# A graph kernel on one core: tensor product in two chunks of 128 columns, convolution with an unsummed vector part

## The chip, the cores and the metric

The kernel runs on one core of one Trainium2 chip. The metric is the device time of one execution in microseconds; lower is better. The engines are PE (TensorE), DVE (VectorE), ACT (ScalarE), POOL (GpSimd) and SP (SyncE, which issues most of the transfers).

## What is computed

Four graph layers run over 12,500 nodes of 32 features and 200,000 edges, sorted by destination. Each layer normalises the node rows, takes the rows of the edges' sources, forms a message per edge and adds up the messages of each destination. The layers are three rounds of plain propagation, a tensor product, attention, and a convolution with weights per edge. The two that the change touches are these:

```python
# L1: tensor product; feats: 8 scalars and 8 vectors of the source, sh: 1 + 3 + 5 edge values
for idx, (le, ln, lo) in enumerate(COMBOS):            # six combinations
    base = jnp.einsum('ijk,ei,emj->emk', CG[le, ln, lo], sh[le], feats[ln])
    msg[lo] = msg[lo] + jnp.einsum('io,eik->eok', W[idx], base)
agg = segment_sum(msg, tgt, num_segments=N)

# L3: convolution; w: four 8 x 8 matrices per edge from an MLP of its features
m0 = ALPHA * (einsum('ei,eio->eo', s_e * sh0, w_000) + C110 * einsum('eim,em,eio->eo', v_e, sh1, w_110))
m1 = ALPHA * (einsum('ei,em,eio->eom', s_e, sh1, w_011) + einsum('eim,eio->eom', v_e * sh0, w_101))
out0, out1 = segment_sum(m0, dst, n), segment_sum(m1, dst, n)     # plus a self term per node
```

All of it is in fp32.

## The kernel before

Edges are worked in groups of 384: 128 partitions times T = 3. There are S = 522 groups, in NI = 87 turns of U = 6 (attention takes NIA = 58 turns of 9). A pass walks all groups once per sweep; the destinations of a group lie within a window of W = 64 nodes, and one sweep is enough for these inputs. So the passes stand in this order: three propagation passes (they also run the MLP that makes the per-edge weights and stores them in the table `tab_w`), the tensor product, attention, the convolution. Between passes the accumulated node rows are turned back and normalised.

Within a pass each engine runs its own loop, and semaphores count groups. `back(here, before, u, k)` gives the group that lies k behind the current one, so every stage has a fixed lag.

- POOL issues three indirect transfers per group (`gather`, L1048), one per T, each fetching 128 rows of 32 floats by index. A buffer holds six groups; `gather` waits until the slot of the group six before is free.
- ACT makes the one-hot matrix of the destinations (`make_onehot`): three squares (L1085) and a relu (L1090).
- DVE forms the messages. In the tensor product (`multiply`, L541) it is one product of 9 x 32 = 288 columns for each of the three T, 864 elements. In the convolution it is a chain: `cv_products` (L803 for the scalar part, three times L808 for the vector part), `cv_source` (L786), `cv_sums` (L816, adds eights of 1152 elements), `cv_source_dots` (L794), `cv_scale` (L822). `add_window` (L450) adds a finished window into the accumulator `acc`. In the convolution the window's column in `acc` comes from `lagging_columns`, which loads six registers at the head of a turn (L432); in the tensor product each addition loads its own.
- PE multiplies messages and one-hots into PSUM (L1446 in the convolution, 72 rows). In the tensor product (L1340) the 288 columns are three chunks of 96, nine matmuls per group, that appear as 18 records. ACT copies the result to SBUF (L1138) and PE folds it with `w_fold` to 32 rows (L1330, 6 records).
- SP loads the indices of the next turn by halves (`next_indices`), and for each group the edge values `sh` and, in the convolution, 768 weights per edge row (`w_in`).

In the convolution the order on ACT is one-hot, then wait for the gathered rows, then a copy (L1228) and three scalings by `sh` (L1230) into `source`; on DVE, per group, the products of the group before, the source of this one, the sums, the dots, the scaling, then the addition of the group four behind. The final stage folds `acc` with `cv_fold` and adds the self term (L1464, L1466), and DVE adds it to the node rows (L847).

## Time and profile before

| | us |
|---|---|
| median of the 2 runs shown | 13040.15 (13035.8 to 13044.49) |
| the profiled execution | 13014.94, of it 13013.1 from the first to the last instruction |
| busy: PE, DVE, ACT, POOL | 7629.6, 5104.6, 5397.7, 9040.3 |
| mean granted TensorE clock | 0.905 of full speed |

The profile is of one execution. A busy share over the whole span mixes six passes with different limits, so the rows below are cut by pass. Times in a timeline are counted from the first instruction. In a row of grouped instructions the first number after the bar is the busy time in us, the second the mean duration of one in ns, and after the second bar stands the idle time of the engine ahead of them with what ended it.

### The profile page before, as it was taken

The numbers are of one execution on the slowest core, as the hardware profiler recorded it, in microseconds if no ns is written. First come the engines' busy times: TensorE is split into PE (matmuls) and PEld (weight loads), VectorE is DVE, ScalarE is ACT, GpSimd is POOL, SyncE is SP. The second block draws the span as 40 slices with busy tenths as digits, with TensorE's granted clock in tenths as the row PEclk, the third lists the DMA queues.
The fourth block names the chain that finished last, engine by engine and source line by source line (L and its number), as shares of the span: only waits on it lengthen the run. The fifth ranks groups of instructions, "written<-read, shape, count | busy, mean of one in ns | idle before, by whom it ended". The sixth has DMA issues, their size and how long they took to land.

```text
span 13013.1 us, 215818 instructions
## 1 busy us (share of the span) xinstructions
PE 7629.6 (59%) x36858; PEld 5704.2 (44%) x36858; DVE 5104.6 (39%) x13242; ACT 5397.7 (41%) x18359; POOL 9040.3 (69%) x9404
## 2 busy tenths in 40 slices
PE   4666666666666666665999999755555542222225
PEld 2333334333334333334999999644444431111114
DVE  2111111111111111112333333466666668888884
ACT  3333332333333333332333333265665544444442
POOL 6777775777776777775777777377777747666673
PEclk9999999999999999999999999999999975555555
DMA  2222222333332222221111111244444424444442
GB/s 58 53 53 53 53 53 46 53 53 53 53 53 47 53 53 53 53 53 42 17 17 17 17 16 17 54 108 106 106 106 105 106 66 105 105 107 105 105 106 56
DMA packets 1580345, 825.74 MB, mean 63 GB/s; under 512 B 1037408, under 2 KB 1483974, under 8 KB 1579269
## 3 DMA queue, kind: packets, MB, share of 16 engines
q1 hardware_dynamic: 1279621, 593.61, 18.5%
q0 software_dynamic: 300672, 231.52, 11.6%
q8 instruction: 23, 0.38, 0.0%
q14 instruction: 29, 0.24, 0.0%
HBM read 598.58 MB, written 225.35 MB: 63 GB/s over the span
## 4 chain that ended last, share of the span: by engine, by line
POOL 27%; issue 22%; DVE 19%; PE 16%; DMA 7%; DVEq 5%; ACT 2%; POOLq 1%; ACTq 0%; SPq 0%
POOL rows L1048 27%; PE psum L1277 5%; DMA rows<-tab,idx 5%; DVE msg L816 4%; DVE arena L808 4%; PE psum L1298 3%; PE psum L1268 3%; PE psum L1252 2%; DVEq L432 2%; DMA rows<-tab_tp,idx 2%; DVE arena L656 1%; PE psum L1390 1%; DVEq L439 1%; DVE score L647 1%; DVE arena L633 1%
## 5 line engine op out<-in xcount | busy, mean ns | idle before, releaser
L1048 POOL DMA_INDIRECT rows<-tab,idx x4698 | 4437.9, 945 | 1608.8 <-issue 1515.2
L1085 ACT ACTIVATE dist<-iota,rel 128x64 f32<-128x64 f32 (+1 forms) x9396 | 2647.6, 345 | 426.8 <-DVE off L414 236.4
L1298 PE MATMUL psum<-onehot,rows 128*33 128x64 f32 x9396 | 1324.9, 312 | 2301.8 <-DMA rows<-tab,idx 1407.4
L1298 PEld LDWEIGHTS psum<-onehot,rows 128*33 128x33 f32 x9396 | 959.8, 167 | 3172.4 <-issue 3047.4
L1048 POOL DMA_INDIRECT rows<-tab_cv,idx x1566 | 1549.3, 989 | 813.1 <-issue 377.5
L1048 POOL DMA_INDIRECT arena<-tab_kv,idx x1566 | 1482.2, 946 | 791.7 <-issue 484.7
L450 DVE TENSOR_TENSOR acc<-acc,psum 33x64 f32 (+2 forms) x2610 | 555.4, 213 | 3705.5 <-PE psum L1298 3686.5
L1048 POOL DMA_INDIRECT rows<-tab_tp,idx x1566 | 1566.7, 1000 | 576.1 <-issue 440.1
L1090 ACT ACTIVATE onehot<-dist,one 128x192 f32<-128x192 f32 (+1 forms) x3132 | 1507.2, 481 | 756.3 <-PE psum L1446 446.1
L1340 PE MATMUL psum<-onehot,arena 128*96 128x64 f32 x9396 | 1641.0, 371 | 79.3 <-DVE arena L541 78.2
L1112 ACT ACTIVATE arena<-psum,b 64x384 f32<-64x384 f32 x522 | 300.6, 576 | 3248.6 <-PE psum L1268 3248.6
L1340 PEld LDWEIGHTS psum<-onehot,arena 128*96 128x96 f32 x9396 | 1543.3, 278 | 172.9 <-issue 132.2
L1446 PE MATMUL psum<-onehot,msg 128*72 128x64 f32 x3132 | 512.3, 336 | 1759.2 <-DVE acc L450 1586.6
L1277 PE MATMUL psum<-w,arena 65*128 65x256 f32 x3132 | 1528.8, 661 | 0.0
L1446 PEld LDWEIGHTS psum<-onehot,msg 128*72 128x72 f32 x3132 | 414.7, 233 | 1856.8 <-DVE acc L450 1675.7
L541 DVE TENSOR_TENSOR arena<-rows,sh 128x864 f32<-128x864 f32 x522 | 561.9, 1076 | 1398.5 <-DMA rows<-tab_tp,idx 1344.4
L1277 PEld LDWEIGHTS psum<-w,arena 65*128 65x128 f32 x3132 | 965.2, 328 | 274.7 <-issue 87.1
L497 DVE COPY arena<-psum 128x768 f32<-128x768 f32 x522 | 500.0, 958 | 1333.9 <-PE psum L1277 1333.9
L1268 PE MATMUL psum<-arena,w 32*64 32x384 f32 x1044 | 802.0, 869 | 73.8 <-DMA arena<-in_feat 46.2
L1408 PE MATMUL psum<-msg,onehot 128*128 128x41 f32 x3132 | 750.0, 408 | 1.6 <-DVE msg L678 1.0
L1408 PEld LDWEIGHTS psum<-msg,onehot 128*128 128x128 f32 x3132 | 722.2, 331 | 20.6 <-DVE acc L708 1.1
L816 DVE TENSOR_REDUCE msg<-arena 128x144 f32<-128x1152 f32 x522 | 702.9, 1347 | 0.0
(193 smaller groups left out, 7200.9 us busy)
## 6 DMA issues: line engine op xcount, KB each, us to landing
tab_w<-arena SPq DMA_DIRECT2D x522, 384.0 KB
arena<-tab_w SPq DMA_DIRECT2D x522, 384.0 KB, 3.2
arena<-tab_dst SPq DMA_DIRECT2D x522, 192.0 KB
rows<-tab,idx POOLq DMA_INDIRECT x4698
arena<-in_feat SPq DMA_DIRECT2D x522, 48.0 KB
rows<-tab_tp,idx POOLq DMA_INDIRECT x1566, 2.4
arena<-tab_kv,idx POOLq DMA_INDIRECT x1566
rows<-tab_cv,idx POOLq DMA_INDIRECT x1566
```

Source lines behind the costliest of these rows:

```text
L450: V.tensor_tensor(window, window, psum[0:k, bank + u % 2, 0:W], ALU.add).then_inc(p["agg_free"], 1)
L541: V.tensor_tensor(prod[:, u % 2, :, :].rearrange("p t (j f) -> p t j f", j=SHK), rows[:, u, :, 0:D].unsqueeze(2).to_broadcast([P, T, SHK, D]),
L816: V.tensor_reduce(cv_msg[:, u, :, 0:48], products.rearrange("p t (q i) -> p t q i", i=DH), AX, ALU.add).then_inc(cv["prod_step"], 1)
L1048: pool.indirect_dma_start(into[:, u, j, 0:width], None, source[:, :], bass.IndirectOffsetOnAxis(ap=idx[:, u, j:j + 1], axis=0)).then_inc(p ...
L1085: ins = A.activation(dist[:, j * width:(j + 1) * width], iota[:, 0:width], ACT.Square, bias=rel[:, bass.ds(it * ring + u, 1), j])
L1090: A.activation(into, dist[:, 0:T * width].rearrange("p (t n) -> p t n", t=T), ACT.Relu, bias=one[:, 0:1], scale=-1.0).then_inc(p["onehot_s ...
L1268: M.matmul(psum[0:MLP, 2 + 5 * (u // C), 0:ST], w1[:, :], feat[:, u:u + C, :].rearrange("p a e -> p (a e)"), start=True, stop=True).then_i ...
L1277: ins = M.matmul(psum[:, 3 + 2 * (u // C) + a // 2, a % 2 * 256:(a % 2 + 1) * 256], hidden[:, u + a, :], w2[:, :], start=True, stop=True)
L1298: ins = M.matmul(psum[0:D + 1, u % 2, 0:W], rows[:, u, j, 0:D + 1], onehot[:, u, j, :], start=(j == 0), stop=(j == T - 1))
L1340: ins = M.matmul(psum[0:96, s % 2, c * W:(c + 1) * W], prod[:, s % 2, j, c * 96:(c + 1) * 96], onehot[:, s, j, :], start=(j == 0), stop=(j ...
L1408: ins = M.matmul(psum[:, 5 + r, 0:ATM], at_onehot[:, r, j, :], at_msg[:, u, j, :], start=(j == 0), stop=(j == T - 1))
L1446: ins = M.matmul(psum[0:CVM, 5 + s % 2, 0:W], cv_msg[:, s, j, :], onehot[:, s, j, :], start=(j == 0), stop=(j == T - 1))
```

## The change

In the tensor product the 288 columns become 4 x 32 (all features for the first four edge values) and 5 x 24 (only the vector features for the other five), 248 columns, padded to 256: two chunks of 128 instead of three of 96. PE has 12 records and 4 for the fold. DVE forms them with two products of 384 and 360 elements. The product buffer has three slots instead of two, the scatter, the copy, the fold and the addition each run one group later, and on ACT the fold copy stands ahead of the one-hot.

In the convolution the vector part is no longer summed over the eight inputs by DVE. Its 192 products per T go straight into the message, which has 240 columns padded to 256; the sum over inputs is part of a fold matmul, as in the tensor product. For that the fold moves from the final stage into the pass: scatter in two chunks (12 records), copy by ACT, fold by PE (4 records), addition of 32 rows. ACT no longer scales 32 values per T, but writes the vectors scaled and repeated eight times (192 values per T), so DVE needs one product of 576 where there were three of 192, and its reduction has 576 elements instead of 1152. The gathered rows land directly in `source`, and one short DVE product scales the scalars. The gather and the weights load now wait for the vector products of the group six before (`prod_step`) and not for its message. The addition lags by five groups. `lagging_columns` is used in both passes, now without bounds checks. The attention pass computes and waits as before; only how its slot condition is handed to `gather` is written in another way.

```diff
-CVM = 72
+CVM = 240
+CVP = 256
...
                 _, found = nc.values_load_multi_w_load_instructions(
-                    column[0:1, bass.ds(at_first, n)], engines=[mybir.EngineType.DVE], min_val=0, max_val=largest)
+                    column[0:1, bass.ds(at_first, n)], engines=[mybir.EngineType.DVE], min_val=0, max_val=largest,
+                    skip_runtime_bounds_check_because="the columns are clamped to the accumulator where they are written")
...
-                dve.wait_ge(tp["scattered"], g - 1 + U)
-                V.tensor_tensor(prod[:, u % 2, :, :].rearrange("p t (j f) -> p t j f", j=SHK),
-                                rows[:, u, :, 0:D].unsqueeze(2).to_broadcast([P, T, SHK, D]),
-                                sh[:, u, :, :].unsqueeze(3).to_broadcast([P, T, SHK, D]),
+                dve.wait_ge(tp["scattered"], g - 2 + U)
+                V.tensor_tensor(prod[:, u % C, :, 0:P].rearrange("p t (j f) -> p t j f", j=4),
+                                rows[:, u, :, 0:D].unsqueeze(2).to_broadcast([P, T, 4, D]),
+                                sh[:, u, :, 0:4].unsqueeze(3).to_broadcast([P, T, 4, D]), ALU.mult)
+                V.tensor_tensor(prod[:, u % C, :, P:248].rearrange("p t (j f) -> p t j f", j=5),
+                                rows[:, u, :, DH:D].unsqueeze(2).to_broadcast([P, T, 5, D - DH]),
+                                sh[:, u, :, 4:SHK].unsqueeze(3).to_broadcast([P, T, 5, D - DH]),
                                 ALU.mult).then_inc(tp["prod_ready"], 1)
...
+                V.tensor_tensor(source[:, u, :, DH:2 * DH], source[:, u, :, 2 * DH:3 * DH],
+                                sh[:, u, :, 0:1].to_broadcast([P, T, DH]), ALU.mult)
...
-                for m in range(3):
-                    ins = V.tensor_tensor(
-                        products[:, :, 192 + 64 * m:256 + 64 * m].rearrange("p t (o i) -> p t o i", o=DH),
-                        w[:, :, 192:256].rearrange("p t (o i) -> p t o i", o=DH),
-                        source[:, u, :, 24 + m:48:3].unsqueeze(2).to_broadcast([P, T, DH, DH]), ALU.mult)
-                ins.then_inc(cv["prod_step"], 1)
+            def cv_vector_products(itg, it, u):
+
+                g, r = number(itg, u), u % C
+                dve.wait_ge(cv["scattered"], g + 1 + U - C)
+                V.tensor_tensor(cv_msg[:, r, :, 0:192].rearrange("p t (m x) -> p t m x", m=3),
+                                w_in[:, u, :, 192:256].unsqueeze(2).to_broadcast([P, T, 3, 64]),
+                                vectors[:, r, :, :].rearrange("p t (m x) -> p t m x", m=3),
+                                ALU.mult).then_inc(cv["prod_step"], 1)
...
-                    now, last, fourth = (back(here, before, u, k) for k in (0, 1, 4))
+                    now, last, fifth = (back(here, before, u, k) for k in (0, 1, 5))
                     if last:
-                        cv_products(*last)
+                        cv_scalar_products(*last)
                     if now:
                         cv_source(*now)
                     if last:
-                        cv_sums(*last)
+                        cv_vector_products(*last)
                     if now:
                         cv_source_dots(*now)
                     if last:
+                        cv_sums(*last)
+                    if fifth:
+                        add_window(cv, D, "folded", 2, 3, *fifth, columns[u])
+                    if last:
                         cv_scale(*last)
-                    if fourth:
-                        add_window(cv, CVM, "scattered", U, 5, *fourth, columns[u])
...
+                        sp.wait_ge(cv["prod_step"], 3 * number(a[0], u) + 2)
+                        sp.dma_start(w_in[:, u, :, :], tab_w[bass.ds(s, 1)].rearrange("a p t k -> (a p) t k")
+                                     ).then_inc(cv["edge_loaded"][u], 16)
...
-            gather(cv, tab_cv, D, rows, "msg_ready")
+            gather(cv, tab_cv, D, source[:, :, :, 16:48], lambda itg, u: (cv["prod_step"], 3 * number(itg, u) + 2))
...
+                    if a := back(here, before, u, 3):
+                        g, s = number(a[0], a[2]), a[2]
+                        act.wait_ge(cv["scattered"], g + 1 + U)
+                        act.wait_ge(cv["folded"], g + 1)
+                        A.activation(cv_fold_in[:, s % 2, :], psum[:, 5 + s % 2, 0:2 * W], ACT.Copy
+                                     ).then_inc(cv["fold_copied"], 1)
...
+                        act.wait_ge(cv["prod_step"], 3 * g + 2 + 3 * (U - C))
                         for j in range(T):
-                            ins = A.activation(source[:, s, j, 16:48], rows[:, s, j, 0:D], ACT.Copy,
-                                               scale=sh[:, s, j, 0:1])
+                            ins = A.activation(vectors[:, s % C, j, :].rearrange("p (m o i) -> p m o i", m=3, o=DH),
+                                               source[:, s, j, 24:48].rearrange("p (i m) -> p m i", m=3).unsqueeze(2)
+                                               .to_broadcast([P, 3, DH, DH]), ACT.Copy, scale=sh[:, s, j, 0:1])
                         ins.then_inc(cv["scaled"], 1)
+                        make_onehot(cv, *a, U, 0, W, onehot[:, u, :, :])
...
-                        for c in range(3):
+                        for c in range(2):
                             for j in range(T):
-                                ins = M.matmul(psum[0:96, s % 2, c * W:(c + 1) * W],
-                                               prod[:, s % 2, j, c * 96:(c + 1) * 96],
+                                ins = M.matmul(psum[:, s % 2, c * W:(c + 1) * W], prod[:, s % C, j, c * P:(c + 1) * P],
                                                onehot[:, s, j, :], start=(j == 0), stop=(j == T - 1))
```

## Rows read from the trace of the kernel before

**Rows 1.** Windows, by pass: length, busy us (count) of PE, PEld, DVE, ACT, POOL; PEclk, DMA share, GB/s

```profile
4111.00:6068.00 1957.00, 1178.81 (x4512) 688.78 (x4512) 287.48 (x701) 748.77 (x2262) 1478.53 (x1566) 1.00 0.24 53
6166.00:8211.00 2045.00, 2009.87 (x12487) 1855.71 (x12488) 645.47 (x1042) 789.38 (x2608) 1566.69 (x1566) 1.00 0.14 17
8392.00:10484.00 2092.00, 1044.30 (x5670) 911.56 (x5670) 1424.67 (x4992) 1243.72 (x4626) 1482.20 (x1566) 1.00 0.45 106
10633.00:12847.00 2214.00, 506.72 (x3096) 409.97 (x3096) 1870.74 (x4658) 1049.02 (x4172) 1549.27 (x1566) 0.50 0.46 106
12870.00:13013.00 143.00, 137.22 (x490) 113.01 (x489) 7.14 (x25) 14.46 (x25) 0.00 (x0) 0.50 0.03 12
```

**Rows 2.** The gather's line, by pass: duration ns min/median/max, first and last start us

```profile
L1048 POOL DMA_INDIRECT rows<-tab,idx x1566: 940/944/2131, 4111.6 to 6066.2; - x196
...
L1048 POOL DMA_INDIRECT rows<-tab_tp,idx x1566: 940/944/1830, 6166.3 to 8209.0; - x196
...
L1048 POOL DMA_INDIRECT rows<-tab_cv,idx x1566: 938/944/1530, 10633.7 to 12845.3; - x196
```

**Rows 3.** Groups of instructions in the tensor product's pass, 6166 to 8211 us

```profile
L1048 POOL DMA_INDIRECT rows<-tab_tp,idx x1566 | 1566.7, 1000 | 576.1 <-issue 440.1 <-DVEq L534 99.2 <-DMA idx<-in_src 18.9
...
L541 DVE TENSOR_TENSOR arena<-rows,sh 128x864 f32<-128x864 f32 x521 | 560.8, 1076 | 1394.1 <-DMA rows<-tab_tp,idx 1340.0 <-PE psum L1340 54.0
```

**Rows 4.** Timeline of the tensor product: start us, us, engine, instruction, [idle before]

```profile
7003.68 3.14 PE L1340 MATMUL psum<-onehot,arena 128*96 128x64 f32 x18
...
7020.77 1.10 DVE L541 TENSOR_TENSOR arena<-rows,sh 128x864 f32<-128x864 f32 x1 [2.53 <-DMA rows<-tab_tp,idx]
7020.78 0.94 POOL L1048 DMA_INDIRECT rows<-tab_tp,idx  x1 [0.30 <-issue]
...
7024.48 1.06 DVE L541 TENSOR_TENSOR arena<-rows,sh 128x864 f32<-128x864 f32 x1 [2.39 <-DMA rows<-tab_tp,idx]
7024.52 1.83 POOL L1048 DMA_INDIRECT rows<-tab_tp,idx  x1 [0.30 <-issue]
```

**Rows 5.** Groups of instructions in the convolution's pass, 10633 to 12847 us

```profile
L1048 POOL DMA_INDIRECT rows<-tab_cv,idx x1566 | 1549.3, 989 | 813.1 <-issue 377.5 <-DVE msg L822 161.5 <-DVEq L779 149.9
L816 DVE TENSOR_REDUCE msg<-arena 128x144 f32<-128x1152 f32 x517 | 696.2, 1347 | 0.0
L808 DVE TENSOR_TENSOR arena<-arena 128x192 f32<-128x192 f32 x1553 | 553.3, 413 | 0.0
...
L803 DVE TENSOR_TENSOR arena<-arena 128x576 f32<-128x576 f32 x518 | 392.8, 758 | 326.6 <-issue 292.3 <-ACT arena L1230 3.7 <-DVE msg L822 0.4
...
L1090 ACT ACTIVATE onehot<-dist,one 128x192 f32<-128x192 f32 x522 | 237.7, 455 | 478.2 <-PE psum L1446 446.1
...
L450 DVE TENSOR_TENSOR acc<-acc,psum 72x64 f32 x514 | 112.1, 218 | 9.5
```

**Rows 6.** Timeline of the convolution, near its end

```profile
12836.36 0.94 POOL L1048 DMA_INDIRECT rows<-tab_cv,idx  x1 [0.30 <-issue]
...
12839.44 0.22 ACT L1228 ACTIVATE arena<-rows 128x24 f32<-128x24 f32 x1 [1.45 <-DMA rows<-tab_cv,idx]
...
12842.12 0.98 PE L1446 MATMUL psum<-onehot,msg 128*72 128x64 f32 x6 [5.87 <-DVE acc L450]
12842.14 0.76 DVE L803 TENSOR_TENSOR arena<-arena 128x576 f32<-128x576 f32 x1
12842.55 1.16 POOL L1048 DMA_INDIRECT rows<-tab_cv,idx  x1 [1.35 <-DVE msg L822]
...
12845.88 0.76 DVE L803 TENSOR_TENSOR arena<-arena 128x576 f32<-128x576 f32 x1
```

**Rows 7.** The chain that ended last, between two turns of the convolution: start us, us

```profile
12017.33 0.82 DVEq L432
...
12019.85 0.10 DVEq L799
```

**Rows 8.** The same chain in the attention pass, ten column loads without bounds checks

```profile
9005.43 1.06 DVEq L439
```

More of the change, by code:

```diff
@@ L261, in sems @@
             p = {k: sem(f"{name}_{k}") for k in
-                 ("window_step", "table_ready", "onehot_step", "scattered", "done", "post_ready") + more}
+                 ("window_step", "onehot_step", "scattered", "post_ready") + more}
             p["idx_loaded"] = [sem(f"{name}_idx_loaded{h}") for h in range(slots // C)]
@@ L531, in _ @@
             marks["tp"] = node.n
+            dve.wait_ge(dst_stored, 32)
+            step(V.memset(prod[:, :, :, 248:256], 0.0))
             before_pass(D)
@@ L549, in tp_turn @@
                         multiply(*a)
-                    if a := back(here, before, u, 3):
-                        add_window(tp, D, "folded", 2, 2, *a)
+                    if a := back(here, before, u, 4):
+                        add_window(tp, D, "folded", 2, 2, *a, columns[u])
             windowed(tp, tp_turn)
@@ L776, in _ @@
             marks["cv"] = node.n
-            before_pass(CVM)
-            for name, r in (("agg_free", 2), ("msg_ready", U), ("source_step", 1)):
+            step(V.memset(cv_msg[:, :, :, CVM:CVP], 0.0))
+            before_pass(D)
+            for name, r in (("agg_free", 2), ("msg_ready", U), ("source_step", 1), ("prod_step", 3 * U)):
                 dve.sem_inc(cv[name], r)
@@ L827, in cv_turn @@
             def cv_turn(here, before):
-                columns = lagging_columns(here, before, off, 4, U, NP)
+                columns = lagging_columns(here, before, off, 5, U, NP)
                 for u in range(U):
-                    now, last, fourth = (back(here, before, u, k) for k in (0, 1, 4))
+                    now, last, fifth = (back(here, before, u, k) for k in (0, 1, 5))
                     if last:
-                        cv_products(*last)
+                        cv_scalar_products(*last)
                     if now:
@@ L1035, in _, with gather @@
             n_sweeps = pool.value_load(n_sweeps_i[0:1, 0:1], min_val=1, max_val=NP // W)
-            def gather(p, source, width, into, slot_free, done=0, ring=U, n=NI, sweeps_of=n_sweeps, free_at_once=1):
+            def gather(p, source, width, into, slot_free, done=0, ring=U, n=NI, sweeps_of=n_sweeps):
                 with pool.Fori(0, sweeps_of) as sweep:
@@ L1241, in _ @@
             pe.wait_ge(loaded, 16 * len(loads))
-            M.matmul(psum[0:96, 0, 0:48], sel8[:, :], w_l1[:, :, :].rearrange("i k o -> i (k o)"),
-                     start=True, stop=True)
-            M.matmul(psum[0:D, 1, 0:16], sel8[:, 0:D], si[:, :, :].rearrange("i k o -> i (k o)"),
+            for c in range(2):
+                M.matmul(psum[:, 0, 64 * c:64 * c + 48], sel8[:, c, :], w_l1[:, :, :].rearrange("i k o -> i (k o)"),
+                         start=True, stop=True)
+            M.matmul(psum[0:D, 1, 0:16], sel8[:, 0, 0:D], si[:, :, :].rearrange("i k o -> i (k o)"),
                      start=True, stop=True).then_inc(spread_w, 1)
@@ L1324, in tp_turn @@
                 for u in range(U):
-                    if a := back(here, before, u, 2):
+                    if a := back(here, before, u, 3):
                         g, s = number(a[0], a[2]), a[2]
@@ L1328, in tp_turn @@
                         pe.wait_ge(tp["agg_free"], g + 1)
-                        for c in range(3):
+                        for c in range(2):
                             ins = M.matmul(psum[0:D, 2 + s % 2, 0:W], w_fold[:, c, :],
-                                           fold_in[:, s % 2, c * W:(c + 1) * W], start=(c == 0), stop=(c == 2))
+                                           fold_in[:, s % 2, c * W:(c + 1) * W], start=(c == 0), stop=(c == 1))
                         ins.then_inc(tp["folded"], 1)
-                    if a := back(here, before, u, 0):
+                    if a := back(here, before, u, 1):
                         g, s = number(a[0], a[2]), a[2]
@@ L1531, in _coupling @@
         si[8 + m:D:3, 1, 8 + m::3] = 8 ** -0.5
-    sel = np.zeros((8, 96), np.float32)
-    for r in range(96):
+    sel = np.zeros((8, 2, P), np.float32)
+    for r in range(P):
         f = r % D
-        sel[f if f < 8 else (f - 8) // 3, r] = 1.0
+        sel[f if f < 8 else (f - 8) // 3, 0, r] = 1.0
+    for r in range(120):
+        sel[r % 24 // 3, 1, r] = 1.0
     return cg, si, sel
```

156 lines of the change are left out of this document (84 added, 72 removed).

## Prediction

> **What bounds the kernel now.** I read the windows first, cut by pass, because the page's shares are a mean over stages with different limits [rows 1]. Each of the passes shown handles 522 groups of 384 edges, and each starts three gathers per group on POOL, 1566 in all. In the third propagation pass POOL is busy for 1478 of 1957 us, and its first and last gather start 4111.6 and 6066.2 [rows 2]. With the last one's 0.94 us that is 1955.5 us, or 3.746 us a group: three gathers of 0.944 us and 0.30 us of issue after each. No other engine is as full there. This is the floor that the gathers set, and I measure both changed passes against it.
>
> The tensor product's gathers run from 6166.3 to 8209.0 [rows 2], a pass of 2043.7 us, 88 over the floor. PE is busy for 2010 of 2045 us [rows 1], so it looks like the bound, but POOL's own line says otherwise. The median gather is still 0.944 us and the mean is 1.000 [rows 2, 3]; 1566 times the difference is 88 us, the whole excess. The timeline shows what a long gather is [rows 4]. VectorE's product (L541) starts at 7020.77, the gather at 7020.78, and it takes 0.94. The next product starts at 7024.48, the gather 0.04 later, and it takes 1.83. So a gather that starts just behind this product waits for nearly all of it. About 0.87 us each makes some 100 such gathers. PE's own work, 2010 us or 3.85 a group [rows 1], is a second limit just below the 3.915 us that POOL takes.
>
> The convolution's gathers run from 10633.7 to 12845.3 [rows 2], 2212.5 us, 257 over the floor. There POOL idles for 161.5 us on the last VectorE instruction of a message (L822), and VectorE's largest lines never wait [rows 5]. VectorE repeats every 3.74 us (12842.14 to 12845.88) [rows 6]. At the end of a turn of six groups the chain shows 2.52 us in which it loads window columns, 12017.33 to 12019.85 [rows 7]. Six steps of 3.7 and these make 24.7 us; the pass has 25.4 (2212.5 / 87 turns), so 0.7 more goes at the turn. So VectorE bounds the convolution. It is also where PE runs at the half granted clock, 0.50 [rows 1].
>
> **The change, part by part.** *Tensor product, PE.* 18 records of 96 columns become 12 of 128, and 6 fold records become 4. The 18 take 3.14 us [rows 4], about 0.16 each, in proportion 0.213 for 128 columns. 12 x 0.213 plus 4 x 0.11 and the two hand-overs of about 0.25 make 3.5 us against 3.85. This alone moves nothing but the limit, which falls behind POOL's 3.75. *Tensor product, VectorE.* The 864-element product becomes one of 384 and one of 360. The length goes from 1.076 for 864 [rows 3] to 0.758 for 576 [rows 5], 1.1 ns an element, so 384 elements take about 0.55. Rows arrive as before, so gathers start behind the first product as often as now, 100 times. Each then waits for the first part only: 0.87 less 0.5 is 0.36 us. 100 x 0.36 = 36, rounded to 38 over the floor: 1993 us, **50 us less**. Ends: 0 less if the second product holds the same gather too, 88 less if none is held. The column loads now stand together ahead of the turn; VectorE idles for 1394 of 2045 us there [rows 3] and hides them. The fold copy is put ahead of the one-hots on ACT and the scatter one group later on PE: deeper pipelining, covered by the same slack, a few us once at the end.
>
> *Convolution, VectorE.* Removed: three products of 192 (3 x 0.413) and half of the reduction over 1152 elements (1.347) [rows 5]. Added: one product of 576 (0.758), one of 24 elements (at most 0.22, the nearest row being the 64-wide addition). The durations before add up to 4.24 us in a step of 3.7, so 0.5 overlap. After: 0.76 + 0.76 + 0.67 + 5 small ones of 0.22 = 3.3, less 0.45, is 2.85 us. The column loads are issued without bounds checks. The attention loop does ten such loads in 1.06 us once [rows 8], so I take 1.1 for 2.52. A turn: 6 x 2.85 + 1.1 + 0.7 = 18.9 us against POOL's 22.5. VectorE stops being the bound, even if I am off by 15%.
>
> *Convolution, ACT.* Out go a copy of 24 elements and three scalings of 32, in come three scalings of 192 and the fold copy. In the tensor product squares, one-hot and a larger fold copy take 789 us, 1.5 a group [rows 1]. A scaling of 192 elements is priced as the one-hot of 192, 0.455 [rows 5], three in 1.4 us. That is 2.9 us a group, under 3.75. *PE*: 6 records become 16. Six of 72 columns take 0.98 us at the half clock [rows 6], 0.12 each after the first, the same per column as 0.16 for 96 at the full clock. So 12 x 0.213 and 4 x 0.12 and the hand-overs make 3.5 at either level, just under POOL. *SyncE*: a weights load now waits only for the vector products of the group six before, the sh load behind it for that group's message; the gathers wait for those vector products too. Behind them in the queue stand the index loads. All of that is done some four groups ahead of its use once VectorE keeps up, so the 161.5 us wait on L822 goes. The cover is four groups, some 15 us; without it each would cost its landing time.
>
> *What is late next: the gathers themselves.* A gather that starts at 12842.55, inside the 576-element product of 12842.14, takes 1.16 instead of 0.94; its undisturbed part begins 0.13 us before the product ends [rows 6]. The changed loop has two such products per group. Lower bound: the convolution's gathers average 0.989 now [rows 5], 0.045 over the median, 70 us in the pass. Upper bound, if starts fall evenly over a group of 3.9 us: 3 gathers x 2 products x 0.6^2 / (2 x 3.9) = 0.28 us a group, 145 us. By order of events: a group's rows are seen 2.1 us after its third gather ends (12837.30 to 12839.44) [rows 6], so the next third gather starts 0.7 us behind VectorE's vector chain, inside the vector product that runs from 0.3 to 1.0; the other two mostly miss. That gives 0.2 to 0.3. I take 0.22 a group, 115 us. The pass is then 1955 + 115 = 2070, **142 us less** (ends: 257 less with no hold, 70 less by a third over the even spread). VectorE's tail behind the last gather (12846.2 to the final stage at about 12870 [rows 1]) shrinks to some 13 us, **11 less**. The final stage has the same records; a full clock entering it could give up to 38 us (490 records in 143 us are 0.29 each against 0.213), I take none.
>
> *Rule of the skill against this change.* [Rows 4] show a gather held by a VectorE product whose inputs are both in SBUF. The Trainium skill, SBUF — State Buffer, "Who interferes with whom", says that such an instruction contends with a GpSimd instruction that reads SBUF and that whoever comes first keeps the shared ports to the end; the trace agrees. Were each of the two long products to hold one gather for its whole 0.76 us, by that rule the convolution would lose 790 us against the floor instead of 115, and the kernel would end near 13,510.
>
> **Sum.** 50 + 142 + 11 = 203 us off the profiled execution's 13013.1 us span (13014.9 in all): 12,812. The median of the runs shown is 13040.15, 25 above it; off that it is **12,837 us**, 1.6% faster.
>
> **Rivals.** (a) *Ports stay free.* In the attention pass VectorE is busy for 1425 of 2092 us [rows 1], yet POOL's 1482.2 us for 1566 gathers are 0.946 each. If the phases miss, the passes lose 30 us in all: 88 + 257 - 30 + 11 = 326 less, 12,714. Against it: 0.989 in rows 5. (b) *ACT becomes the bound.* The three scalings read with a stride of three and repeat each value; if they took 0.9 instead of 0.455 each, ACT had 4.2 us a group, the convolution gained nothing: 12,990. It begins to count from 0.75 each. No row has this access. (c) *Slower: port holding locks in.* Each long product of the convolution catches one gather almost from its start: 2 x 0.6 us x 522 = 626 over the floor, pass 2581, 369 more, the tensor product unchanged: 13,400. The pass loses from 0.49 us a group, the kernel is 2% slower from 1.1. For it: the landing of rows ties VectorE's start to the gathers. Against: a delayed gather moves the next landing away. (d) *VectorE stays the bound.* If the two long products and the waits between them stretch the step to 3.6, a turn has 23.5 us, 4.0 us a group with some holding: 12,900.
>
> **How the numbers follow.** Forecast 0.58, its own range 12,740 to 12,930; (a) 0.24; (b) 0.07; (c) 0.05; (d) 0.06. About 2% is what a measurement of this kernel can tell from no change; that is 261 us, under 12,779. Faster: (a) and a tenth of the forecast, 0.30. Slower: (c), 0.05. Same: 0.65. Leaving out (c), most of (b) and the outer part of (a), the range is 12,720 to 12,960.
>
> **What would show it.** Right: the tensor product's gather pass near 1993 us with PE's share down to about 0.9 and long gathers of 1.3 instead of 1.8 us; the convolution's pass near 2070 us, VectorE idle on rows arriving, the mean gather about 1.02 with holds behind the two 576-element products, POOL no longer waiting on messages. Wrong: gathers waiting on VectorE or ACT, scalings over 0.75 us, a mean gather at 0.95 (a) or above 1.15 (c).

## The result and the profile after

The changed kernel takes 12843.17 us (12842.85 to 12843.5), against 13040.15 before: ratio 0.9845, interval 0.9821 to 0.9869. The prediction was 12,837. The profiled execution of after has 12841.0 us from first to last instruction, 172 less than before's 13013.1. Before's profiled execution lies 25 us below the median of its runs (13014.94 against 13040.15); after's is one of its two runs and lies at the median.

| from trace, us | before | after | predicted |
|---|---|---|---|
| three propagation passes | 1957.7, 1955.6, 1955.5 | 1961.2, 1958.6, 1959.2 | no change |
| tensor product's gathers | 2043.6 | 1997.4 | 1993 |
| attention's gathers | 2091.3 | 2093.4 | no change |
| convolution's gathers | 2212.5 | 2105.9 | 2070 |
| last gather to the final stage | 23.7 | 14.9 | 13 |
| final stage | 143 | 120 | 143 |

The windows of after: third propagation pass, tensor product, convolution, final stage. Columns as in [rows 1].

```profile
4118.00:6078.00 1960.00, 1178.74 (x4512) 688.40 (x4512) 287.77 (x701) 748.81 (x2262) 1482.06 (x1566) 1.00 0.24 53
6177.00:8175.00 1998.00, 1749.51 (x8321) 1576.00 (x8321) 595.38 (x1561) 777.47 (x2608) 1520.26 (x1566) 1.00 0.15 17
10600.00:12707.00 2107.00, 1736.20 (x8301) 1573.46 (x8301) 1462.18 (x4163) 1461.33 (x4166) 1628.77 (x1566) 0.50 0.48 112
12722.00:12841.00 119.00, 113.15 (x486) 98.88 (x484) 7.14 (x25) 14.42 (x25) 0.00 (x0) 0.50 0.03 14
```

Against [rows 1], PE falls from 2010 to 1750 us in the tensor product and rises from 507 to 1736 in the convolution. VectorE falls from 1871 to 1462 in the convolution. There POOL grows from 1549 to 1629 us for the same 1566 gathers.

The groups of after that answer to [rows 3] (the first two lines) and [rows 5]:

```profile
L1068 POOL DMA_INDIRECT rows<-tab_tp,idx x1566 | 1520.3, 971 | 576.4 <-issue 451.8 <-DVEq L541 99.3 <-DVE arena L551 21.3
L548 DVE TENSOR_TENSOR arena<-rows,sh 128x384 f32<-128x384 f32 x521 | 299.4, 575 | 1401.0 <-DMA rows<-tab_tp,idx 1401.0
...
L1068 POOL DMA_INDIRECT msg<-tab_cv,idx x1566 | 1628.8, 1040 | 627.2 <-issue 425.9 <-DVEq L791 150.1 <-DVE arena L826 18.6
L1256 ACT ACTIVATE arena<-msg,sh 128x192 f32<-128x192 f32 x1563 | 753.2, 546 | 560.3 <-DMA msg<-tab_cv,idx 548.5 <-DVE arena L817 11.3
L817 DVE TENSOR_TENSOR arena<-arena,msg 128x576 f32<-128x576 f32 x521 | 399.5, 767 | 205.1 <-issue 177.1 <-ACT arena L1256 0.9
L826 DVE TENSOR_TENSOR arena<-arena 128x576 f32<-128x576 f32 x520 | 391.1, 752 | 0.0
L798 DVE TENSOR_TENSOR msg<-msg,sh 128x24 f32<-128x24 f32 x521 | 95.7, 184 | 439.0 <-DMA msg<-tab_cv,idx 438.7
```

The 161.5 us in which POOL waited for a message [rows 5] are gone (18.6 remain, on L826). VectorE and ACT now idle on rows arriving, 439 and 549 us: the gathers set the pace. But they are slower ones: their mean went from 989 to 1040 ns. The timeline of after shows why, first in the tensor product, then in the convolution:

```profile
7017.73 0.56 DVE L548 TENSOR_TENSOR arena<-rows,sh 128x384 f32<-128x384 f32 x1 [2.49 <-DMA rows<-tab_tp,idx]
7017.83 1.27 POOL L1068 DMA_INDIRECT rows<-tab_tp,idx  x1 [0.30 <-issue]
...
12698.07 0.76 DVE L817 TENSOR_TENSOR arena<-arena,msg 128x576 f32<-128x576 f32 x1
12698.43 1.22 POOL L1068 DMA_INDIRECT msg<-tab_cv,idx  x1 [0.30 <-issue]
...
12699.95 0.96 POOL L1068 DMA_INDIRECT msg<-tab_cv,idx  x1 [0.30 <-issue]
12700.01 0.75 DVE L826 TENSOR_TENSOR arena<-arena 128x576 f32<-128x576 f32 x1
12701.21 0.94 POOL L1068 DMA_INDIRECT msg<-tab_cv,idx  x1 [0.30 <-issue]
```

The gathers that start 0.10 us behind L548 and 0.36 behind L817 are held to about 0.13 us before the product's end; the one at 12699.95, ahead of L826, is not. In after's convolution 301 gathers are held behind the start of L817 and lose 90 us, 131 behind that of L826 and lose 55: 145 of the 150 us that the pass is over the floor. The sum (L833), as long with 0.74 us but with one input, holds none, though 326 gathers start inside it.

### The profile page after: what moved, and what is told of

It reads as the page before. It is cut to its first block, busy times and chain, and to the rows that moved or that the text cites. A ratio compares the mean times of both kernels' runs of the same rounds, so it can differ in the third digit from the quotient of the medians.

```text
span 12841.0 us, 219138 instructions
## 1 busy us (share of the span) xinstructions
PE 8580.1 (67%) x37904; PEld 6576.7 (51%) x37904; DVE 4638.1 (36%) x13246; ACT 5800.2 (45%) x18359; POOL 9086.5 (71%) x9404
## 3 DMA queue, kind: packets, MB, share of 16 engines
q1 hardware_dynamic: 1279713, 593.61, 18.6%
## 4 chain that ended last, share of the span: by engine, by line
POOL 35%; issue 23%; PE 15%; DMA 10%; DVE 10%; DVEq 3%; ACT 2%; POOLq 1%; ACTq 0%; SPq 0%
POOL rows L1068 29%; POOL msg L1068 6%; PE psum L1307 5%; DMA rows<-tab,idx 4%; DMA msg<-tab_cv,idx 4%; PE psum L1328 3%; PE psum L1298 3%; PE psum L1282 2%; DVE arena L667 1%; DMA rows<-tab_tp,idx 1%; PE psum L1419 1%; DVEq L444 1%; DMA idx<-in_src 1%; DVE score L658 1%; DVE arena L644 1%
## 5 line engine op out<-in xcount | busy, mean ns | idle before, releaser
L1068 POOL DMA_INDIRECT rows<-tab,idx x4698 | 4447.6, 947 | 1608.8 <-issue 1526.5
L1068 POOL DMA_INDIRECT msg<-tab_cv,idx x1566 | 1628.8, 1040 | 627.2 <-issue 425.9
L1068 POOL DMA_INDIRECT arena<-tab_kv,idx x1566 | 1485.7, 949 | 789.9 <-issue 483.6
L1068 POOL DMA_INDIRECT rows<-tab_tp,idx x1566 | 1520.3, 971 | 576.4 <-issue 451.8
L455 DVE TENSOR_TENSOR acc<-acc,psum 33x64 f32 (+1 forms) x2610 | 544.7, 209 | 3693.7 <-PE psum L1328 3685.5
L1477 PE MATMUL psum<-onehot,arena 128*128 128x64 f32 x6264 | 1472.6, 425 | 410.0 <-ACT dist L1106 353.1
L1477 PEld LDWEIGHTS psum<-onehot,arena 128*128 128x128 f32 x6264 | 1375.7, 330 | 512.4 <-issue 511.4
L1370 PE MATMUL psum<-onehot,arena 128*128 128x64 f32 x6264 | 1474.0, 426 | 52.6 <-DVE arena L551 52.6
L1370 PEld LDWEIGHTS psum<-onehot,arena 128*128 128x128 f32 x6264 | 1375.8, 330 | 141.7 <-issue 139.1
L1256 ACT ACTIVATE arena<-msg,sh 128x192 f32<-128x192 f32 x1566 | 754.6, 546 | 563.3 <-DMA msg<-tab_cv,idx 551.5
L548 DVE TENSOR_TENSOR arena<-rows,sh 128x384 f32<-128x384 f32 x522 | 299.9, 575 | 1405.4 <-DMA rows<-tab_tp,idx 1405.4
```

The source lines that it names most:

```text
L455: V.tensor_tensor(window, window, psum[0:k, bank + u % 2, 0:W], ALU.add).then_inc(p["agg_free"], 1)
L1068: pool.indirect_dma_start(into[:, u, j, 0:width], None, source[:, :], bass.IndirectOffsetOnAxis(ap=idx[:, u, j:j + 1], axis=0)).then_inc(p ...
L1256: ins = A.activation(vectors[:, s % C, j, :].rearrange("p (m o i) -> p m o i", m=3, o=DH), source[:, s, j, 24:48].rearrange("p (i m) -> p ...
L1370: ins = M.matmul(psum[:, s % 2, c * W:(c + 1) * W], prod[:, s % C, j, c * P:(c + 1) * P], onehot[:, s, j, :], start=(j == 0), stop=(j == T ...
L1477: ins = M.matmul(psum[:, 5 + s % 2, c * W:(c + 1) * W], cv_msg[:, s % C, j, c * P:(c + 1) * P], onehot[:, s, j, :], start=(j == 0), stop=( ...
```

## The experiments

**The theory.** Each of the two changed passes lasts the gathers' floor of 1955.5 us plus what VectorE's products with both inputs in SBUF hold back. **Rivals:** another engine or the chain is the bound; any long VectorE instruction holds gathers; the gain comes from one line (the bounds checks), not from the new products. All of them ran beside runs of the kernel before on chips where that took 13,084 to 13,091 us.

**e1, the loads without bounds checks alone.**

```diff
                     column[0:1, bass.ds(at_first, n)], engines=[mybir.EngineType.DVE], min_val=0, max_val=largest,
+                    skip_runtime_bounds_check_because="...")
```

> The kernel before with one line of the change alone: the six window columns of a convolution turn are loaded without bounds checks; products, scalings and pipeline are those of before. My theory (VectorE bounds the convolution before, and the gathers bound it afterwards): the 2.52 us that the loads of a turn take fall to 1.1, the turn goes from 25.4 to about 24.0 us, the pass from 2212.5 to about 2090, and the kernel loses about 120 us: 12,920. VectorE stays the bound, POOL still idles on the last VectorE instruction of a message. If so, this line by itself carries most of what the whole convolution part carries (107 us in its pass), and the rest of that part is taken back by the gathers. Rival one (the loads overlap other work): under 30 us off, 13,010 or more, and the gain came from the reshaped products. Rival two (the gathers bound the convolution even before): the same little.

Measured: 12944.56 us, before 13084.17, ratio 0.9892 (0.9876 to 0.9909); convolution pass 2069.7. Its chain at a turn and its groups:

```profile
11911.06 0.81 DVEq L432
...
11911.91 0.10 DVEq L800
```

```profile
L1049 POOL DMA_INDIRECT rows<-tab_cv,idx x1566 | 1546.5, 988 | 673.5 <-issue 406.8 <-DVEq L780 150.3 <-DMA idx<-in_src 67.4
L817 DVE TENSOR_REDUCE msg<-arena 128x144 f32<-128x1152 f32 x517 | 694.8, 1344 | 0.0
```

The loads end 0.85 us after L432's start, where it was 2.52 [rows 7]; 1.67 us less in each of 87 turns is 145. VectorE is still the bound here (its sum never waits, L817 has 0.0 idle), but the pass fell by 143 us, 20 more than expected. In this pass the one line gives more than the whole restructured convolution, whose pass is 2106.

**e2, the tensor product's part alone** (the two products, two chunks, later folds; each addition loads its own column).

> The kernel before with the tensor product's part of the change alone (two chunks of 128, two products on VectorE, the fold one group later), each addition loading its own window column; the convolution is untouched. My theory (a gather that starts behind the first product waits for that product only): the pass goes from 2043.6 to about 1997, the long gathers from 1.8 to 1.3 us, the total is 46 to 50 us lower: 12,993. Rival (TensorE's work was the limit in this pass, and gathers merely waited with it): PE falls from 3.85 to about 3.4 us a group and the pass to the floor of 1956, 88 us lower: 12,952. Rival two (part of the 46 us in the combined kernel came from the column loads standing together ahead of the turn): under 25 us off, above 13,015.

Measured: 13008.31 us, ratio 0.9942 (0.9925 to 0.9958); pass 2024.6. Neither number fits: 76 us less, not 46 to 50, yet the pass is not at the floor. e4 shows that on this chip the kernel before has a longer pass too, 2113.3 us.

**e4, the kernel before on the same chip.**

> The kernel before, looked at on the chip that runs e1 to e3. In the changed kernel's trace the untouched propagation passes are 3 us longer than before and the median gather 947 ns instead of 944. If that is a difference between chips or runs, this look has untouched passes that differ from 1955.5 and 1957.7 us by as much, and the kernels of e1 to e3 show the same gather as this one, whatever they change. If the change causes it (moved code, moved buffers), this look has 944 ns and 1955.5 us and e2 or e3 has 947 ns beside it on the same chip.

Measured: 13083.5 us, one run. The gather's line in the tensor product's pass, first e4, then e2:

```profile
L1048 POOL DMA_INDIRECT rows<-tab_tp,idx x1566 | 1636.3, 1045 | 575.7 <-issue 440.4 <-DVEq L534 98.8 <-DMA idx<-in_src 21.3
```

```profile
L1054 POOL DMA_INDIRECT rows<-tab_tp,idx x1566 | 1547.7, 988 | 575.9 <-issue 452.2 <-DVEq L537 99.0 <-DVE arena L547 22.2
```

In [rows 3] the same kernel had a mean of 1000 ns and a pass of 2043.6; here it has 1045 and 2113.3. The untouched propagation passes are 1957.7, 1955.7 and 1955.6, as before. What differs is the count: 188 held gathers instead of 105, at 0.84 us each in both. In e2 it is 201 at 0.35: the pass is 89 us below e4's, and 16 us of that are lost again in e2's attention pass and convolution. In e4 the product starts some 25 ns earlier against the gathers (in the median 281 ns behind the end of the gather before it, 305 in before), and [rows 4] show how thin the line is: 0.01 us behind the product's start a gather goes through, 0.04 behind it is held. In before's trace all 105 held gathers start 46 ns or more behind it, and 156 that start up to 45 ns behind it go through. The changed product follows the same order: 107 held at a median of 313 ns (after), 160 at 296 (e12), 201 at 279 (e2). So the price of one hold is firm and the count is not. What shifts the product by these 20 to 30 ns isn't shown. The 3 us per propagation pass in after's trace are no part of the change either: they are absent in e12.

**e3, the convolution's part alone.**

> The kernel before with the convolution's part of the change alone (products, scalings, two chunks of 128, gathers straight into the source tile, columns loaded without bounds checks); the tensor product is untouched. My theory (the parts are additive, since they lie in different passes): convolution pass 2212.5 to about 2106, VectorE's tail 9 us and the final stage 23 us shorter, together about 139 us: 12,901. Rival (the clock that the convolution runs at, or what enters it, depends on the tensor product's part): the pass differs from 2106 by over 15 us or its granted clock from 0.50, and the total of e2 and e3 misses the 197 us of the combined kernel by over 20 us.

Measured: 12956.73 us, ratio 0.9904 (0.9887 to 0.992); pass 2109.8, from the last gather to the end 134.8 us (before 166.9), granted clock of the pass 0.50. The spans of e4, e2 and e3 give 73 + 128 = 201 us; e12, the whole change, has 239 less than e4. The 38 between them lie in held gathers, whose number differs in each run, and 7 us in the attention pass of e2; the parts add up within that.

**e5, every long product with one input in PSUM.** ACT copies the edge values of the tensor product to a bank and writes its scaled vectors there, VectorE writes the 24 source scalars there. Same arithmetic. To make room in PSUM the scaled vectors have two slots instead of three and the convolution's fold one bank instead of two, which leaves the other engines less slack, not more.

```diff
+                edge = psum[:, 4 + u % 2, 0:T * SHK].rearrange("p (t k) -> p t k", t=T)
-        vectors = part(LN + 7488, C * T * 192).rearrange("p (r t k) -> p r t k", r=C, t=T)
+        vectors = psum[:, 0:4, :].rearrange("p (r b) n -> p r (b n)", r=2)[:, :, 0:960].rearrange("p r (t k) -> p r t k", t=T)[:, :, :, 0:192]
+        scalar_in = psum[:, 7, 0:2 * T * 24].rearrange("p (r t k) -> p r t k", r=2, t=T)
```

> The changed kernel with the same arithmetic, but each long VectorE product has one of its two inputs in PSUM: the tensor product's edge attributes are copied there by ACT (one copy of 27 elements a group more), the convolution's scaled vectors are written there by ACT, and its 24 source scalars by VectorE (one more copy of 24 elements). What the change computes is unchanged. Theory one (a gather is held only by a VectorE product that reads both inputs from SBUF): the gathers' mean falls from 0.971 and 1.040 to 0.947 to 0.96, the tensor product's pass from 1997 to about 1965, the convolution's from 2106 to about 1970, and the total by 150 to 175 us to about 12,680. Rival one (any long VectorE instruction that touches SBUF holds a gather): the means and the passes stay, total 12,840 or a little more for the added copies. Rival two (with the holds gone another engine bounds the pass, ACT with PSUM writes or VectorE with one more instruction): mean gather 0.95 but POOL idle on a VectorE or ACT line, passes at 2000 to 2100, total 12,700 to 12,800.

Measured: 12641.48 us, before 13089.72, ratio 0.9656 (0.964 to 0.9672). Windows (tensor product, convolution), the gather's line in each, and a stretch of the convolution:

```profile
6166.00:8122.00 1956.00, 1748.67 (x8317) 1575.21 (x8317) 581.34 (x1562) 826.76 (x3129) 1479.02 (x1566) 1.00 0.14 17
...
10547.00:12504.00 1957.00, 1731.23 (x8293) 1571.92 (x8294) 1498.01 (x4683) 1475.61 (x4164) 1480.01 (x1566) 0.50 0.52 120
...
L1071 POOL DMA_INDIRECT rows<-tab_tp,idx x1566 | 1479.4, 945 | 575.7 <-issue 452.5
L1071 POOL DMA_INDIRECT msg<-tab_cv,idx x1566 | 1480.5, 945 | 627.8 <-issue 444.0
...
11500.91 0.76 DVE L820 TENSOR_TENSOR arena<-arena,psum 128x576 f32<-128x576 f32 x1
11501.18 0.94 POOL L1071 DMA_INDIRECT msg<-tab_cv,idx  x1 [0.30 <-issue]
```

The product is as long as before (0.76) and the gather starts 0.27 us inside it, where L1068 took 1.22 in the row of after above. Now it takes 0.94. In the convolution 527 gathers start inside one of the two long products, and the longest of them takes 0.96 us. Both passes stand at the floor, 1956.3 and 1957.4, and one gather in each exceeds 1.1 us; the expectation had left 9 and 14 us over it. VectorE and ACT work longer here than in after (1498 and 1476 us in the convolution, 1462 and 1461 in after). So neither their load nor the chain was the bound. This version is 448 us below the kernel before on its chip; the changed one is 234 below the kernel before on the chip of e12.

By the Trainium skill, SBUF — State Buffer, "Who interferes with whom", a VectorE instruction with at most one SBUF input, outside the perf modes that take two ports, does not contend with GpSimd. e5 agrees with its 0.94 us.

**e6 and e7, one long VectorE instruction done twice**, the first time into a tile that nobody reads: the scalar product (two SBUF inputs) or the sum (one).

```diff
+                V.tensor_tensor(again[:, :, :].rearrange("p t (o q) -> p t o q", o=DH),
+                                w_in[:, u, :, 0:192].rearrange("p t (o q) -> p t o q", o=DH),
+                                source[:, u, :, 0:24].unsqueeze(2).to_broadcast([P, T, DH, 24]), ALU.mult)
```

```diff
+                V.tensor_reduce(rows[:, 0, :, 0:24], products[:, :, :].rearrange("p t (q i) -> p t q i", i=DH),
+                                AX, ALU.add)
```

> The changed kernel with the convolution's scalar product (576 elements, both inputs in SBUF, about 0.77 us) done twice a group, the first time into a tile that nobody reads. Output as before. VectorE's busy time rises from 2.8 to 3.57 us a group, still under the 4.03 us a group that the pass has. Theory one (ports): one more product of the same kind holds gathers as the first does; the two it has hold 0.28 us a group now, so the third adds 0.1 to 0.2 us a group, 50 to 100 us, and the gathers' mean rises from 1.040 to 1.07 to 1.11: 12,890 to 12,940. Rival (the pass is bound by the chain of VectorE and ACT steps and not by holds): 0.77 us more a group, 400 us, with the gather's mean at 1.04 and POOL idle on VectorE: 13,240. Rival two (VectorE's load plays no part at all): 12,843. It is to be read beside the doubled sum, which adds as much VectorE time.

> The changed kernel with the convolution's sum over 576 elements (one input, in SBUF, about 0.74 us) done twice a group, the first time into a tile that nobody reads. Output as before. It adds the same VectorE time as the doubled product. Theory one (only products with two inputs in SBUF hold gathers): the gathers' mean stays near 1.040, the pass within 20 us of 2106, the total within 20 us of 12,843. Rival one (any long VectorE instruction holds a gather): the same 50 to 100 us more as in the doubled product, gather mean 1.07 to 1.11. Rival two (chain or VectorE bound): about 400 us more, POOL idle on VectorE.

Measured: 12881.88 us (ratio 0.984, 0.9824 to 0.9857) with the product, 12834.51 (0.9801, 0.9785 to 0.9818) with the sum. The gather's line in e6 and in e7:

```profile
L1072 POOL DMA_INDIRECT msg<-tab_cv,idx x1566 | 1667.9, 1065 | 627.1 <-issue 415.1 <-DVEq L792 150.1 <-DVE arena L837 35.4
```

```profile
L1070 POOL DMA_INDIRECT msg<-tab_cv,idx x1566 | 1619.1, 1034 | 627.7 <-issue 419.6 <-DVEq L791 150.8 <-DVE arena L826 26.8
```

Both make VectorE busy for some 320 us more (1795 and 1778 instead of 1462). The sum costs nothing (pass 2096), the product 40 us (pass 2145), in holds. In e7's convolution 557 gathers start inside one of the two sums, and none of them takes over 0.954 us; in before's, 732 start inside the sum of 1.35 us (L816), and none takes over 0.953. So length and load of VectorE are not what holds a gather; two SBUF inputs are. The size was below the 50 to 100 us expected: the holds of the two old products moved with the new one, and in e7 they moved without costing (234 gathers behind the vector product, 42 behind the scalar one).

**e8, 72 rows again in the final stage.**

```diff
-                        ins = M.matmul(here, acc[0:D, 4 * (c - 1) + j:NP:NB], ident[0:D, 0:D],
+                        ins = M.matmul(here, acc[0:72, 4 * (c - 1) + j:NP:NB], ident[0:72, 0:D],
```

> The changed kernel with the second matmul of the final stage over 72 partitions again, as in the kernel before, instead of 32; the 40 added rows are zero, the output is unchanged. The final stage took 143 us before and takes 120 now. Theory one (the 72 rows of weights cost it: records after such a load stand 327 and 264 ns apart in the trace of before, 245 now): the stage returns to about 143 us and the total rises by 23 us to 12,866. Rival (the shorter stage comes from something else, such as the order in which banks or copies come free, or the clock): it stays at 120 us and the total at 12,843.

Measured: 12867.89 us, ratio 0.9831 (0.9814 to 0.9847).

```profile
12717.00:12860.00 143.00, 137.32 (x490) 113.22 (x490) 7.14 (x25) 14.44 (x25) 0.00 (x0) 0.50 0.03 12
```

The stage is back at 143 us for 490 records, [rows 1] to 0.1 us, at the same granted clock. From the last gather to the end it is 158.0 us instead of 135. So the shorter stage comes from the row count of that matmul. A fold of 72 rows alternates there with a matmul of 32. Whether 72 costs by itself or the alternation does wasn't tried.

**e9 and e10, only one of the convolution's two long products freed.**

> The changed kernel, the tensor product untouched; of the convolution's two long products only the vector product has an input in PSUM (ACT writes the scaled vectors there). In the changed kernel's trace 131 gathers that start behind the vector product are held for 55 us in all, and 301 behind the scalar product for 90. Theory one, holds add up: the 55 us go, the 90 stay, pass 2106 to about 2050, total 12,790. Theory two, holds move: a gather that is no longer held comes earlier and meets the other product instead, as in the doubled sum, where the shares swapped (234 behind the vector product, 42 behind the scalar one) and the total hardly moved; then the pass stays between 2080 and 2120. If neither product's hold mattered (against the freed kernel's result), both this and the next stay at 2106.

> The changed kernel, the tensor product untouched; of the convolution's two long products only the scalar product has an input in PSUM (VectorE writes the 24 source scalars there, one copy more). Theory one, holds add up: the 90 us behind it go, pass 2106 to about 2016, total 12,755. Theory two, holds move to the vector product: at most all 521 groups meet it near its start, 0.6 us each, so the pass could lie anywhere from 1960 up to 2260; I expect 2050 to 2100 and a count behind the vector product well above 131.

Measured: 12784.55 us (ratio 0.9763, 0.9747 to 0.9779) and 12748.01 (0.9738, 0.9721 to 0.9754); passes 2044.3 and 2007.8, expected by theory one 2050 and 2016. The gather's line in e9 and e10:

```profile
L1068 POOL DMA_INDIRECT msg<-tab_cv,idx x1566 | 1567.4, 1001 | 627.0 <-issue 441.3 <-DVEq L791 150.1 <-DVE arena L826 17.1
```

```profile
L1070 POOL DMA_INDIRECT msg<-tab_cv,idx x1566 | 1530.9, 978 | 627.7 <-issue 428.1 <-DVEq L792 150.8 <-DVE arena L835 32.6
```

In e9 258 gathers are held, all behind the scalar product, for 88 us; in e10 180 behind the vector product, for 50. These are close to the two shares of after, 90 and 55. The holds add up and hardly move when the other product is freed; in e7, with a longer step, they did move.

**e11, the fewest edits:** the kernel before with the tensor product freed as in e5 and the loads of e1; the convolution's products are the old ones.

> The kernel before with three things: the tensor product of the change, its edge attributes read from PSUM as in the freed kernel, and the column loads without bounds checks; the convolution is otherwise that of before. What is computed is unchanged. Theory: the parts are additive by pass. Tensor product pass at the floor, 1956; convolution pass 2070 as with the loads alone; tail and final stage 165. Against the kernel before on the same chip 157 us and 143 us less: total about 12,790, which is below the changed kernel of this case. Rival (an earlier, undisturbed tensor product changes nothing in the convolution, but the loads' gain depends on the state of other queues): convolution pass off 2070 by over 20 us.

Measured: 12793.82 us, before 13091.46, ratio 0.9772 (0.9756 to 0.9788); passes 1955.0 and 2079.3. That is below the changed kernel without a new convolution.

**e12, the changed kernel again.**

> The changed kernel, on the chip of e9 to e11. In four looks at kernels with the old product the tensor product's pass was 2043.6, 2113, 2116 and 2119 us, and with the new product 1997, 2008, 2012, 2018 and 2025: the number of held gathers differs from run to run (105 to 195), not what one hold costs. Theory (where the gather falls against the product is a matter of some 25 ns in the rows' landing): the pass of this look is between 1997 and 2025, held gathers 100 to 200, the total within 20 us of 12,843; on chips with many holds the change is worth about 240 us instead of 197, since the kernel before pays 0.84 us a hold and the changed one 0.35. Rival (the difference comes from something outside this pass): untouched passes differ by over 5 us between looks.

Measured: 12856.97 us, ratio 0.9823 (0.9806 to 0.9839). Passes 2012.2 and 2105.4, 160 held gathers in the tensor product, propagation 1958.2, 1955.2 and 1956.0. Against e4 the change is worth 101 us in the tensor product, 107 in the convolution and 32 behind it.

## Why the prediction was right, and where only its sum was

- **The floor** of 3.746 us a group: right. e5 reaches it in both passes within 2 us.
- **Tensor product, 50 us less:** 46 measured, by the step described. One hold costs 0.35 us, predicted 0.36, and there were 107, predicted 100. That the count would stay was good fortune: between runs it lies from 105 to 201. Between e4 and e12 (two chips) the same step is worth 101 us.
- **VectorE stops being the bound:** right. It is busy for 2.80 us a group (1462 / 522), predicted 2.85. But the step gave the credit to the shorter products as much as to the loads. e1 shows that the loads alone let the pass fall by 143 us. What VectorE gains beyond that is lost again to holds.
- **ACT:** a scaling takes 0.546 us, not the 0.455 of the one-hot that priced it. ACT stays under the bound; rival (b) would have needed 0.75.
- **PE, 3.5 us a group at either clock:** 3.33 (1736 / 522) busy at 0.50 in the convolution, 3.35 (1750 / 522) at 1.00 in the tensor product. PE bounds neither pass: in e5 both are at the floor with the same PE work.
- **Convolution, 142 us less:** 107 measured. The term that was mis-sized is the hold, 0.22 us a group taken, 0.28 measured (145 us / 522). The even spread of starts had given 0.28, but it gives each product half; the runs show 90 and 55 us, so its sum came out better than its parts. The order of events was used to take less, and it was wrong: the gathers held are not the third ones behind the vector product. In after 301 of 432 are held by the scalar product, first and second gathers of a group. That product waits for no rows: it opens VectorE's step, wherever the group before has ended.
- **Tail, 11 less:** 9 measured.
- **Final stage, 0:** 23 less measured. The step said that the stage has the same records and looked at the clock alone. The records are as many, but 196 of the 490 have 32 rows instead of 72, and e8 shows that this is the 23 us. The clock stayed at 0.50.
- **Untouched passes, 0:** the start of the tensor product lay 10.7 us later in after's trace. e12 starts at 6165.5 us, so it belonged to that execution.

The misses in the spans are +4 (tensor product), +35 (convolution), +2 (tail), -23 (final stage), and +13 of untouched work: together the 31 us by which 172 falls short of 203. The total still came out within 6 us, and that is luck. The forecast added to its 12,812 the 25 us by which before's median lay above its profiled execution, as if after had them too. After has none (12842.85 profiled, 12843.17 median), so an offset carried over without a reason made good 25 of the 31 us. What it was isn't shown; an estimate from e4's price is 30 more held gathers in the tensor product, at 0.84 us each. The final stage's 23 us hid another part of the convolution's 35.

**The rivals.** (a), ports stay free because the phases miss, did not come. e5 frees them by another way and is 3.4% faster than before. The case for (a) was the attention pass, where VectorE is busy and gathers aren't held. The trace of before could have shown a reason other than phase: the product that each group makes there (L641) has one input in PSUM. 166 gathers start inside it, and none is held.

```profile
L641 DVE TENSOR_TENSOR arena<-psum,arena 128x288 f32<-128x288 f32 x519 | 237.6, 458 | 38.2 <-DMA arena<-tab_kv,idx 0.7
```

(c), holds that lock in, did not come: 432 gathers in the convolution are held, not 1044. (d) did not come: VectorE idles on rows.

## What to carry to other kernels

Before reshaping work on VectorE, look at which of its long instructions read both inputs from SBUF while GpSimd issues indirect transfers, and price each by the share of starts that fall inside it. Without better knowledge of their phase the even spread is a first estimate: here it gave the sum for two products and not their shares, and for the doubled product it would have been too high. If another engine writes one of the inputs anyway, let it write to PSUM: here that took some 200 us more off the changed kernel (12641.48 in e5, 12843.17 and 12856.97 without), as much as the whole change. And look at each edit of a bundle by itself: one line of register loads carried as much as a new convolution.

## What was not expected of the hardware

**The granted clock did not matter.** e2 ran its whole profiled execution at 0.50, the lower level of 1.2 GHz; its third propagation pass and its tensor product:

```profile
4111.00:6068.00 1957.00, 1178.86 (x4512) 688.58 (x4512) 287.33 (x701) 748.72 (x2262) 1478.64 (x1566) 0.50 0.23 53
6166.00:8191.00 2025.00, 1749.37 (x8321) 1575.92 (x8321) 634.47 (x1561) 777.54 (x2608) 1547.46 (x1566) 0.50 0.14 17
```

PE is busy for 1178.86 us where it was 1178.81 at 1.00 [rows 1], and for 1749.37 where after has 1749.51 at 1.00. Within the tensor product most records stand 213 ns apart in both. After's two runs were at 0.909 and 0.502 in the mean and took 12842.85 and 12843.5 us. So these fp32 matmuls with 32 to 128 columns of weights and 64 of data took the same time at either level. The 38 us that the prediction left open for a full clock in the final stage were a rate of 0.213 us a record; no trace here has that stage at a full clock, and in after most of its matmuls stand 0.21 to 0.25 us apart at 0.50. In after's convolution the clock stays at 0.50 though PE is busy for 82% of it, after an attention pass at 1.00.

**The lock is not symmetric.** A held gather waits for nearly the whole product, but a product that meets a gather loses little. The scalar product of after and that of e5, ns min/median/max:

```profile
L817 DVE TENSOR_TENSOR arena<-arena,msg x522: 757/759/826, 10611.1 to 12713.4; 128x576 f32<-128x576 f32 x174
```

```profile
L820 DVE TENSOR_TENSOR arena<-arena,psum x522: 753/755/756, 10557.2 to 12511.3; 128x576 f32<-128x576 f32 x174
```

None of 522 is over 826 ns, where a gather lasts 944. The section of the Trainium skill named above has the instruction that comes first keep the ports to its end; that holds for the product, not for the gather. [Rows 4], which the prediction took as agreeing, could show the product's side alone. Whether the gather needs the ports only at its start isn't shown.
